# A recommender tower on one core: group 0 brought in as two halves, W2 transposed inside the loop

### Which function is being tuned?

```python
def _cin_layer(X0, Xi, W, b):
    Wr = W.reshape(H, F0_, Fi)
    return jnp.einsum('hjk,bjd,bkd->bhd', Wr, X0, Xi) + b[None, :, None]
# e: (512, 39, 16), field f gathered from tbl_f by ids[:, f]
Xi = X0 = e
for W, b in ((W0, b0), (W1, b1), (W2, b2)):     # each has 128 outputs
    Xi = _cin_layer(X0, Xi, W, b)
    res.append(Xi.sum(axis=2))
z = jnp.concatenate(res, axis=1)
h = jnp.concatenate([z, dense_ctx], axis=1)      # (512, 400)
h = jnp.maximum(h @ W_top1 + b_top1, 0.0)        # 512
h = jnp.maximum(h @ W_top2 + b_top2, 0.0)        # 256
y = h @ W_top3
```

### What does the change do?

Group 0 comes in as two halves of two tiles. For half 0, five gathers bring the rows; VectorE spreads each over the samples (`widen`), ten small matmuls (`half_px`) put the columns into PSUM between the transposes of W1, and ScalarE, TensorE and VectorE make the shifted fields and the products, two chunks to a bank, with layer 0 in 256 columns. Layer 1 then begins on tiles 0 and 1. Half 1 is gathered next, stored to DRAM, loaded back in shifted order and multiplied by GpSimd, and its layer 0 lies in slots of tile 1. W1 comes in two DMAs. The first piece of W2 is loaded after group 0, and all ten banks of W2 are turned in the loop (five were ahead of it). The 24 warming transposes are gone, and the symmetric W0 is made by four wide VectorE operations in place of 37. The shifts of a chunk now stand next to each other (3c + q in place of c + 7q). GpSimd's order of gathers and products for groups 1 to 5 is written out, and groups 1 to 3 have their own slots for layer 0.

```diff
-FIRST_LAYER0_SLOTS = ((1, 8), (2, 0), (2, 2), (2, 5), (2, 8), (3, 1), (3, 4))
-W2_FIRST = 5
-W2_SLOTS = ((4, 6), (4, 9), (5, 6), (5, 9), (6, 9))
+HALF_DIMS_SLOT, HALF_HIGH_SLOT, HALF_LOW_AT = (0, 3), (1, 9), (1, ("sum", 6))
+HALF_LAYER0_SLOTS = {(1, 2): (0,), (1, 3): (1,), (1, 4): (2,), (1, 5): (3,), (1, 6): (4,), (1, 7): (5,), (1, 8): (6,)}
+DIMS_SLOTS = {0: {(2, 5): 1}, 1: {(0, 9): 2, (3, 6): 3}, 2: {(2, 9): 4}, 3: {(0, 9): 5}}
+EARLY_LAYER0 = {0: {(2, 8): (0,), (3, 0): (1,), (3, 2): (2,), (3, 4): (3,), (3, 5): (4,), (3, 7): (5,), (3, 8): (6,)},
+                1: {(1, 8): (0,), (1, 9): (1,), (2, 1): (2,), (2, 4): (3,), (2, 6): (4,), (2, 8): (5,), (3, 1): (6,)},
+                2: {(0, 9): (0,), (1, 2): (1,), (1, 6): (2,), (1, 9): (3,), (2, 4): (4,), (2, 9): (5,), (3, 4): (6,)}}
+HIGH_SLOTS = {0: (3, 9)}
+W2_SLOTS = ((3, 6), (4, 1), (4, 9), (5, 1), (5, 6), (5, 9), (6, 1), (6, 6), (6, 9), (7, 1))
...
# SyncE
-            samples(sp, 0, 0, range(0, QUARTERS // 2))
-            columns(sp, x0a, 0, x0a_in, range(0, TILES // 2))
-            columns(sp, x0t[0], 0, x0t_in[0], range(TILES))
-            store_rows(1, 1)
-            samples(sp, 1, 1, range(QUARTERS))
-            load_rows(1, 1)
-            load_rolled(1, 1)
+            half_rows()     # stores half 1, loads it back rolled, and its columns for tiles 2 and 3
+            load_w2(0)
+            prepare(1, 1)   # stores group 1, loads its rows and rolled rows
             period(0, 0)
...
# GpSimd
-            for c in range(EARLY):
-                pair_chunk(1, c)
-            period(0, 0, 3)
+            gathers(1, 0, 5)
+            spread(0, 0, 0)
+            spread(0, 1, 0)
+            half_products()
+            gathers(1, 5, PER_Q)
+            gathers(2, 0, 5)
+            spread(0, 2, 0)
+            pair_chunks(1, 0, CHUNKS)
+            gathers(2, 5, PER_Q)
+            spread(0, 3, 0)
+            gathers(3, 0, 3)
+            pair_chunks(2, 0, EARLY)
+            spread(1, 0, 1)
+            pair_chunks(2, EARLY, CHUNKS)
...
+            def half_products():
+                cols = half_cols(1)
+                pool.wait_ge(half_x0r_in, 16)
+                pool.wait_ge(half_rolled_in, 16 * 2 * REPS)
+                for c in range(CHUNKS):
+                    rows = chunk_rows(c)
+                    pool.tensor_tensor(pairs[0:rows, c, cols], pairs[0:rows, c, cols], x0r[0:rows, cols],
+                                       ALU.mult).then_inc(pairs_ready, 1)
...
# VectorE
+            def widen(k):
+                dve.wait_ge(half_gathered[k], 16)
+                dve.tensor_tensor(wide[:, k, :].rearrange("p (b d) -> p b d", d=DIM),
+                                  emb[0][:, k, None, :].to_broadcast([P, HALF_B, DIM]),
+                                  mask16[:, :, None].to_broadcast([P, HALF_B, DIM]), ALU.mult).then_inc(wide_ready, 1)
...
# TensorE
+            def half_px(k):
+                pe.wait_ge(wide_ready, k + 1)
+                for t in range(HALF_T):
+                    px = pq[:, t * COLS:(t + 1) * COLS].rearrange("p (q i k) -> p k i q", i=HALF_I, k=HALF_K)
+                    op = pe.matmul(px[:, k], wide[:, k, t * P:(t + 1) * P],
+                                   mask[:, :].rearrange("p (i q) -> p i q", i=HALF_I), start=True, stop=True)
+                if k == HALF_K - 1:
+                    op.then_inc(px_done, 1)
...
-            for n in range(TURNS):
-                turn_weights(n)
-            for i in range(WARM):
-                pe.transpose(p0[:, 0:P], ident[:, :], ident[:, :])
-            turn_fields()
-            turn_shifted(0)
-            turn_shifted(1)
-            for c in range(CHUNKS):
-                layer0(0, c)
-                if c + 2 < CHUNKS:
-                    turn_shifted(c + 2)
+            for n in range(W0_BANKS):
+                turn_w0(n)
+            for b in range(3):
+                turn_w1(b)
+            half_px(0)
+            half_px(1)
+            turn_w1(3)
+            half_px(2)
+            turn_w1(4)
+            turn_w1(5)
+            half_px(3)
+            turn_w1(6)
+            half_px(4)
+            turn_w1(7)
+            half_turn()
+            turn_w1(8)
+            turn_w1(9)
+            half_shift(0)
+            half_shift(1)
+            half_layer0(0, 0)
+            half_layer0(0, 1)
+            half_shift(2)
+            half_layer0(0, 2)
+            half_layer0(0, 3)
+            half_shift(3)
+            for c in range(4, CHUNKS):
+                half_layer0(0, c)
             period(0, 0, 2)
...
```

More of the change, by code:

```diff
@@ L39 @@
 HALF = (FIELDS - 1) // 2
+SHIFTS = HALF + 1
+W0_PAST = (FIELDS + 1) * (FIELDS - 1) + FIELDS * HALF + 1
 BANK_F = 4
@@ L194, in tower @@
         pq = pb("pq")
-        ids_in = sem("ids_in")
+        half_ids_in = [sem(f"half_ids_in{h}") for h in range(HALVES)]
         ids_rest = sem("ids_rest")
+        half_gathered = [sem(f"half_gathered{k}") for k in range(HALVES * HALF_K)]
+        mask16_ready = sem("mask16_ready")
+        wide_ready = sem("wide_ready")
+        px_done = sem("px_done")
+        half_x0t_ready = sem("half_x0t_ready")
+        half_x0t3_ready = sem("half_x0t3_ready")
+        half_shifts_ready = sem("half_shifts_ready")
+        half_turned = sem("half_turned")
+        half_x0r_ready = sem("half_x0r_ready")
+        half_shifted = sem("half_shifted")
+        half_pairs = sem("half_pairs")
+        half_l0_done = sem("half_l0_done")
+        half_x1h_ready = sem("half_x1h_ready")
+        half_x1l_ready = sem("half_x1l_ready")
+        half_z0_ready = sem("half_z0_ready")
+        half_rows_out = sem("half_rows_out")
+        half_again_out = sem("half_again_out")
+        half_x0r_in = sem("half_x0r_in")
+        half_rolled_in = sem("half_rolled_in")
         idx_ready = sem("idx_ready")
@@ L283, in tower, with head_bank, half_cols, chunk_rows @@
         W0_BANKS = -(-CHUNKS // 4)
-        TURNS = W0_BANKS + W_BANKS + W2_FIRST
+        HEAD_RING = [("w0", n) for n in range(W0_BANKS)] + [("w1", b) for b in range(W_BANKS)] + \
+                    [("shift", s) for s in range(DOUBLES)]
+        def head_bank(kind, i):
+            return yb[HEAD_RING.index((kind, i)) % RING]
+        def half_cols(h):
+            return slice(h * HALF_N, (h + 1) * HALF_N)
+        def chunk_rows(c):
+            return ROWS if c < CHUNKS - 1 else LAST_ROWS
+        def doubles(s):
+            return range(2 * s, min(2 * s + 2, CHUNKS))
         def w2_columns(b0, b1):
@@ L354, in load_rows, with rolled @@
                              ).then_inc(x0r_in, 16)
+            def rolled(u, h, cols, done):
+                c0, c1 = ((0, EARLY), (EARLY, CHUNKS))[h]
+                for q in range(REPS):
+                    n = c1 - c0 - (1 if q == REPS - 1 and c1 == CHUNKS else 0)
+                    first = x0d[u, REPS * c0 + q:REPS * c0 + q + FIELDS, cols]
+                    src = bass.AP(first.tensor, first.offset,
+                                  [[GROUP_N, FIELDS], [REPS * GROUP_N, n], [1, cols.stop - cols.start]])
+                    sp.dma_start(pairs[q * FIELDS:(q + 1) * FIELDS, c0:c0 + n, cols], src).then_inc(done, 16)
@@ L356, in load_rolled @@
             def load_rolled(g, u):
-                for h, (c0, c1) in enumerate(((0, EARLY), (EARLY, CHUNKS))):
+                for h in range(2):
                     sp.wait_ge(l0_done if h == 1 else l0_early, g)
[L360 to L365, removed]
+                    rolled(u, h, slice(0, GROUP_N), rolled_in[h])
@@ new lines, in half_rows @@
+            def half_rows():
+                cols = half_cols(1)
+                for k in range(HALF_K):
+                    sp.wait_ge(half_gathered[HALF_K + k], 16)
+                    for i in range(HALF_I):
+                        row = i * HALF_K + k
+                        n = sum(q * PER_Q + row < FIELDS for q in range(QUARTERS))
+                        first = x0d[0, row, cols]
+                        dst = bass.AP(first.tensor, first.offset, [[PER_Q * GROUP_N, n], [DIM, HALF_B], [1, DIM]])
+                        p = i * QUARTERS * HALF_B
+                        sp.dma_start(dst, emb[0][p:p + n * HALF_B, HALF_K + k, :]).then_inc(half_rows_out, 16)
+                sp.wait_ge(embq_ready, 1)
+                for i in range(HALF_I):
+                    for q in range(QUARTERS):
+                        p = (i * QUARTERS + q) * HALF_B
+                        at = q * PER_Q + i * HALF_K
+                        sp.dma_start(embt[HALF_B:2 * HALF_B, :, at:at + HALF_K],
+                                     embq[0][p:p + HALF_B, :, 0:HALF_K]).then_inc(embt_in, 16)
+                sp.wait_ge(half_rows_out, 16 * HALF_STORES)
+                sp.dma_start(x0d[0, FIELDS:ROWS_D, cols], x0d[0, 0:AGAIN, cols]).then_inc(half_again_out, 16)
+                sp.wait_ge(half_again_out, 16)
+                for h in range(2):
+                    rolled(0, h, cols, half_rolled_in)
```

(214 more changed lines are left out.)

292 lines of the change are left out of this document (161 added, 131 removed).

### What does the profiler show before the change?

The page is one execution under the profiler, slowest core; times in us unless marked ns, Lnnn a source line. Parts: engine busy times, 40 slices in busy tenths (PEclk is TensorE's granted clock), DMA queues, the critical chain, the costliest instruction groups (busy, mean ns, idle before and its releaser), DMA issues.

```text
span 662.2 us, 11135 instructions
## 1 busy us (share of the span) xinstructions
PE 636.0 (96%) x2602; PEld 475.9 (72%) x2602; DVE 570.1 (86%) x894; ACT 546.7 (83%) x1911; POOL 358.6 (54%) x394
## 2 busy tenths in 40 slices
PE   3898999999999999999999999999999999999998
PEld 2766777777777777777777777777777777767874
DVE  3567888989898989899998989898989999899890
ACT  2557888889898989898888889898989898899773
POOL 7647775656475655556665656475655133142700
PEclk9899999999999999999999999999999999999999
DMA  8264633233333332413323233333242310200000
GB/s 294 25 109 111 125 52 80 30 72 55 77 57 77 52 81 46 85 44 58 73 34 89 39 66 57 76 56 77 51 82 46 77 46 5 60 28 0 1 0 1
DMA packets 89557, 41.30 MB, mean 62 GB/s; under 512 B 80241, under 2 KB 83313, under 8 KB 87384
## 3 DMA queue, kind: packets, MB, share of 16 engines
q1 hardware_dynamic: 82498, 39.49, 27.3%
q0 software_dynamic: 5120, 1.29, 2.7%
q10 hardware_dynamic: 1904, 0.15, 0.2%
HBM read 36.39 MB, written 1.81 MB: 58 GB/s over the span
## 4 chain that ended last, share of the span: by engine, by line
PE 78%; DVE 7%; ACT 5%; issue 4%; DMA 4%; POOL 1%; DVEq 0%; ACTq 0%; SPq 0%; POOLq 0%
PE yb L993 18%; PE yb L994 18%; PE yb L997 18%; PE p L958 12%; PE pq L970 5%; ACT yb L648 3%; DVE acc L823 3%; DMA emb<-in_table_dram,idx 2%; DMA gram<-in_L_rec_W_dram 2%; DVE x L829 2%; POOL emb L444 1%; DVE yb L807 1%; PE yb L1106 1%; PE p L1051 1%; PE p L1083 1%
## 5 line engine op out<-in xcount | busy, mean ns | idle before, releaser
L648 ACT ACTIVATE yb<-yb,x0t 128x128 f32<-128x128 f32 x1728 | 465.5, 366 | 68.0 <-PE yb L997 63.9
L823 DVE TENSOR_TENSOR acc<-acc,yb 128x512 f32<-128x512 f32 (+1 forms) x512 | 321.5, 671 | 27.6 <-ACT yb L648 27.5
L993 PE MATMUL yb<-w1h,x1h 128*128 128x512 f32 (+1 forms) x640 | 306.5, 479 | 8.7 <-DVE acc L823 7.8
L997 PE MATMUL yb<-w1h,x1l 128*128 128x512 f32 (+1 forms) x640 | 247.4, 387 | 0.0
L994 PE MATMUL yb<-w1l,x1h 128*128 128x512 f32 (+1 forms) x640 | 247.2, 386 | 0.0
L444 POOL DMA_INDIRECT emb<-in_table_dram,idx x160 | 152.6, 954 | 44.8 <-issue 37.4
L993 PEld LDWEIGHTS yb<-w1h,x1h 128*128 128x128 f32 x640 | 120.2, 188 | 66.2 <-DVE acc L823 28.0
L491 POOL TENSOR_TENSOR bdiag<-mask,x0t 128x312 f32<-128x312 f32 x64 | 45.5, 711 | 206.1 <-PE pq L970 205.6
L994 PEld LDWEIGHTS yb<-w1l,x1h 128*128 128x128 f32 x640 | 120.5, 188 | 46.2 <-issue 24.5
L502 POOL TENSOR_TENSOR late<-late,x0r 117x512 f32<-117x512 f32 (+1 forms) x105 | 132.2, 1292 | 11.0 <-DMA late<-x_scratch 10.7
L997 PEld LDWEIGHTS yb<-w1h,x1l 128*128 128x128 f32 x640 | 120.1, 188 | 25.0 <-DVE x1l L778 0.4
(11 more groups left out here) (108 smaller groups left out, 282.2 us busy)
## 6 DMA issues: line engine op xcount, KB each, us to landing
late<-x_scratch SPq DMA_DIRECT2D x45, 312.0 KB
late<-x_scratch SPq DMA_DIRECT2D x30, 234.0 KB
x0r<-x_scratch SPq DMA_DIRECT2D x15, 234.0 KB
emb<-in_table_dram,idx POOLq DMA_INDIRECT x160, 2.7
gram<-in_L_rec_W_dram SPq DMA_DIRECT2D x1, 2496.0 KB, 11.1
late<-x_scratch SPq DMA_DIRECT2D x15, 156.0 KB
x_scratch<-emb SPq DMA_DIRECT2D x75, 20.0 KB
w2t<-in_L_rec_W_dram SPq DMA_DIRECT2D x1, 1280.0 KB, 14.4
```

The source lines that it names most:

```text
L648: op = act.activation(part, part, ACT.Copy, scale=x0t[u][:, t, j:j + 1])
L823: dve.tensor_tensor(part, part, parts(y_bank(t, m), n), ALU.add).then_inc(summed, 1)
L993: pe.matmul(y[:, 0:w], hi, w1h[:, at:at + w], start=True, stop=False)
L997: pe.matmul(y[:, 0:w], lo, w1h[:, at:at + w], start=False, stop=True).then_inc(bank_ready, 1)
```

### What were the times without the change?

| what | value |
|---|---|
| time, median of three | 663.75 us |
| the profiled execution: its time, its span | 663.92 us, 662.2 us |
| TensorE (PE) busy | 636.0 us (96%), 2602 matmuls |
| VectorE (DVE) busy | 570.1 us (86%) |
| ScalarE (ACT) busy | 546.7 us (83%) |
| GpSimd (POOL) busy | 358.6 us (54%) |
| granted TensorE clock, mean | 0.997 of full speed |
| chain that ended last | PE 78%, DVE 7%, ACT 5%, issue 4%, DMA 4%, POOL 1% |

### Faster or slower?

New time over old: 1.1198, so slower.

The changed kernel takes 743.53 us (median of ten runs, 739.86 to 746.82) against 663.69 us before: 1.1198 times the time before, with a 95% interval of 1.1175 to 1.122. It is 79.8 us slower.

A forecast was written before the change was run, and what follows sets the result against it. The prediction took TensorE to bound the kernel from 97 us on, with GpSimd's gathers and products setting the path ahead; 8 us gained at group 1, less 3 and 1, made 4 us and a little more: 658.5 us, between 651 and 665.

The forecast's parts named there:

- The start of the main loop: Head of the kernel: layer 1 was to start at about 25 us in place of 40.60, some 15 us sooner.
- products of half 1: GpSimd multiplies the second half of group 0, stored and loaded back first, until about 36 us, before group 1's last five gathers.
- rows of group 1: Last gathers issued by 43 us; with a 9 us wait and about 4 us for stores, rows come at about 57 us.
- group 1 started at 70 us: After seven GpSimd products ending at 66 us, group 1 starts at about 70 us in place of about 78: 8 us gained.
- groups 2 and 3: In the loop: these groups, now also gathered late, were to lose perhaps another 1 us.
- The slower case: Loads of groups 1 and 2 land some 6 us later, TensorE holds at slots: about 667 us; chance of slower 0.18.
- The turns of W2: Five more turns in the TensorE-bound loop were to cost about 0.6 us each, 3 us together.

### Why was the prediction wrong?

Forecast were 658.5 us, between 651 and 665 us; measured were 743.53 us. The start of the main loop was right within 2 us; what was to follow from it was not.

**The main cause.** The new order starts layer 1 13.6 us sooner, but the rows of the next five pieces (half 1, which is the second half of group 0, and groups 1 to 4) come back from DRAM too late, and TensorE, which works through its program in order, stands at its slots for layer 0 for 11.4 + 18.3 + 12.0 + 9.8 + 13.1 = 64.6 us. With every one of these waits taken away (SyncE's loads ahead of the copies of the samples, gathers of groups 1 and 4 and ScalarE's copy for group 4 sooner, loads of groups 1 to 3 left out) the kernel took 667.9 in place of 743.5 us: 75.6 of the 79.8 us lost.

**Why the rows come late.** The main reason is a place in SyncE's program. The loads stand there behind the copies of the samples, these wait for ScalarE's copy of `emb`, and ScalarE makes that copy in a slot between two banks of layer 1. With nothing but the loads put ahead of the samples the kernel took 697.45 us, 46 us less. The rest hangs on the same distance by other hands: with group 1's gathers issued sooner its wait fell from 14.3 to 9.5 us, and with group 4's gathers and copy brought forward the wait of 12.2 us before it went, and 695.1 became 680.1 us.

**The step that failed.** The prediction followed the engine that makes the products, GpSimd, and its gathers: products of half 1 done at about 36 us, rows of group 1 at 57 us, group 1 started at 70 us, groups 2 and 3 "perhaps another 1 us". The trace has the products of half 1 from 46.60 to 51.4 us, the first product of group 1 at 83.05 us, and its layer 1 at 102.5 us. The prediction left out who may issue a load, and when: ScalarE's slot, and SyncE's order behind it. This could be read from the diff: for group 1 the copy was put at the third tile's bank 5 and the first layer 0 matmul at its bank 8, three banks of three matmuls of 0.23 us, some 2 us apart, while the kernel before needed 14.3 us from the issue of a load to the first product (38.58 to 52.88 us). A way of 16 us or more in a gap of 2 us must be waited for. The rest of the prediction's path was too short as well: with the loads put first, half 1's products still ended at 40.1 us and group 1's first product came at 65.86 us. And group 4, which waited 13.1 us, was not in its sum at all.

The slower case that the prediction named, TensorE held at slots that GpSimd cannot feed, was the right mechanism. It was sized as loads of groups 1 and 2 that land some 6 us late (667 us), where TensorE waited five times, for 9.8 to 18.3 us. Group 4's wait does not come from those ahead of it: with the loads of groups 1 to 3 left out it was still 11.4 us. The wait repeats since each of these groups has its own copy too short a way ahead of its own layer 0 slots; and as the copy stands in a slot of the loop, a TensorE that waits puts the next load off too, so that waiting wins no time for it. The starts of ScalarE's copies of x1, one for each group, show the sum: 27 us behind the kernel before at group 1, then 49, 62 and 78 us, and level from group 4 on, where the kernel's old, deeper order takes over.

On TensorE in order: the Trainium skill's page "PSUM — Partial Sum Buffer", section "Engine vs sequencer instructions", says that matmuls start and complete in program order and that the queues of ScalarE, VectorE and GpSimd are strictly first in, first out. For TensorE the trace agrees: at 217 us it had banks of layer 1 left to do in group 3 and stood 13.1 us at a layer 0 matmul.

```profile
230.43 2.05 PE L1234 MATMUL p<-late,w0t 117*128 117x512 f32 x2 [13.05 <-POOL late L609]
```

**The clock.** Each wait left TensorE at a lower clock. From 10 to 40 us the granted clock was 1.00. From 45 to 50 us, where the wait of 11.4 us ended (at 47.47), it was 0.50, the 1.2 GHz level, and the first matmuls of 512 columns behind the wait followed each other every 0.43 us in place of 0.23 us. The same step of 0.43 us, or of 0.32 us for 384 columns, stands behind the other four waits. TensorE's 2596 recorded matmuls took 644.7 us here and 634.7 us in the kernel without the waits: 10 us, read as a follow-up cost of the waits. With the 64.6 us of waits that makes 74.6 us, next to the 75.6 us that taking them away gave. The Trainium skill's page "TensorE: Matmul & The Clock Gate", section "What's actually happening", names 1.2 GHz as the level of an idle engine, which this agrees with.

**Terms that held, or were mis-sized.** The start of layer 1 was put at 25 us and came at 27.01 us. The turns of W2 were put at 3 us for five more in the loop, 0.6 us each, though the 2.91 us for four that it went by make 0.73 us each. A turn takes TensorE 0.44 us there, so five more are 2.2 us, and it is the waits around them that were left out: leaving out all ten saved 8.4 us, a number unsure by some microseconds, and the kernel without long waits shows TensorE idle for 8.0 us in the stretch that holds them against 0.6 us before. Of that 5.0 us are waits for ScalarE's copies of W2: a turn waits for the copy of the one before, and so does the product for layer 2 in the same bank (4.0 us in four waits). In its profiled execution the kernel without the long waits begins layer 1 13.0 us sooner than the one before, and from group 2 on copies x1 about 3 us later, so it loses 16 us on the way. 7.4 us more of idle time, 2.2 us for five more turns and 3 us of half 1's layer 0 (seven times 0.43 us), which moved from the head into the loop, make 12.6 us of them; the rest stays open. So this kernel is not faster than the one before (1.0078, 1.0051 to 1.0104) in spite of its earlier start. The split is read from the trace; it wasn't tried by itself.

**Ruled out.** The new order of the shifted rows makes, by the diff, their loads out of shorter runs (the profile has 98,527 packets under 8 KB in place of 87,384), but they are no slower. In the kernel before SyncE issued the load of group 1's rows at 38.58 us, and the first product came at 52.88 us, 14.3 us later:

```profile
38.58 0.81 SPq L353 DMA_DIRECT2D x0r<-x_scratch  x1
```

In the changed kernel the two are at 69.16 and 83.05 us, 13.9 us apart. And W2 in the loop is not the main cause: without it the kernel took 735.16 us, and waits of 54.6 us for the whole groups and 10.9 us for half 1 were still there.

### What carries over to other kernels?

When the head of a pipeline is made shorter, price the round trip that feeds the next stages, from the first instruction that gates it (here a copy in another engine's slot) to the slot that needs it, and compare it with the time between the two slots; if it is longer, every group up to the steady state pays the difference, and waiting for one group does not shorten the wait for the next if the next one's gate stands in the stalled loop. In a queue that works in order, put what has a long way to go (loads) ahead of what waits for an engine in the loop. A stage moved into a loop that is bound by one engine costs its waits there too, not only its busy time.

### What did the runs show of the hardware?

A load of one group's rows and shifted rows took about 14 us from SyncE's issue to the first product whether the shifted rows of one load lay next to each other in DRAM or three rows apart (14.3 us before, 13.9 us after, both for group 1; for groups 3 and 4 of the changed kernel 14.2 and 13.9 us). Group 2's took 15.9 us, issued right behind a load of a piece of W2.
